# A fused transformer block on one Trainium2 core: a new order of scores and turns inside a head, and the causal mask added by VectorE as it takes each row's maximum

## Chip, cores, metric

One core of a Trainium2 chip runs the whole block in one launch. The metric is the device time of that launch in microseconds (us). Engines by the profile's names: PE (TensorE matmuls), PEld (its weight loads), DVE (VectorE), ACT (ScalarE), POOL (GpSimd), SP (SyncE, which here only issues DMAs).

## What is computed

```python
mod = (silu(c) @ wmod).reshape(4, 6, 1, 512)          # sa, ca, ga, sb, cb, gb
h = layernorm(x) * (1 + ca) + sa                       # x: 4 x 512 x 512
# latent attention, 16 heads, content width 128, rope width 64
scores = einsum('bqhd,bkhd->bhqk', q, k) * scale
scores = where(causal_mask, -inf, scores)              # causal_mask = triu(ones, k=1)
attn = softmax(scores, axis=-1)
out = einsum('bhqk,bkhd->bqhd', attn, v) @ wo
x = x + ga * out
h = layernorm(x) * (1 + cb) + sb
x = x + gb * (top-4-of-16 experts(h) + sigmoid(h @ sh_gate_w) * shared_expert(h))
```

## The kernel before

The program has three parts in order of time: a setup (weights folded per head, stored as `head_w`), attention (a loop over 4 batches of 512 tokens), and the experts. The change touches the setup's constants and the attention; the experts stay as they are.

**Numbers in two halves.** Every fp32 matmul operand is split in a high and a low part, and `three` (L62) issues three matmuls for one product. ACT makes the high part (a copy), DVE the low part (`low`, L905: value minus high part). So `pt_hi` comes from ACT (`probs_high`, L646) and `pt_lo` from DVE (`probs_low`, L919), and the same for `qc_hi`/`qc_lo` and `ctx_hi`/`ctx_lo`.

**A step of a head.** Each batch runs 17 steps k = 0 to 16. Step k works on head k's scores and on head k-1's probabilities. A head has four tiles i = 0 to 3 of 128 queries each; tile i sees (i + 1) x 128 keys. The work, by helper:

- PE `score` (L730): the scores of tile i into PSUM bank `S0 + i`. Between the content part and the rope part one bf16 matmul of the identity and `mask` (L740) adds -1e30 above the diagonal.
- DVE `maxima` (L925): `mx`, the maximum of each row, then `nmx`, the maximum times minus the scale.
- ACT `exps` (L655): `probs` = exp(scale x score + nmx), with the sum of each row (`sums`).
- DVE `normalize` (L933): `rsum`, the reciprocal of the sum, then `probs` times it.
- PE `turn_probs` (L745): the tile of `probs` transposed into bank `PT` or `CT` (banks 6 and 7 in turn), one step later. The turn of tile 1 uses bank 7, in which the context of the head before it lies until DVE has taken `ctx_lo`, and waits for that.
- ACT `probs_high`, DVE `probs_low`: `pt_hi` and `pt_lo` of that tile.
- PE `queries` (L717): the queries of the next head, into banks 0 and 1. DVE `query_rope` (L908) takes them: `qr_full`, `qr_hi`, `qc_lo`. POOL makes `qr_lo`.
- PE `context` (L759): values times probabilities, once all of `pt_lo` is there. ACT takes `ctx_hi` (L683), DVE `ctx_lo` (L976).

**What sets the order.** Each engine has its own list of instructions, written out by hand in a function `step` for each engine (PE L790, ACT L661, DVE L942, POOL L595, and the loads of `head_w` on SP, L540), and runs it strictly in that order; semaphores tie the lists together. Of the 17 steps of a batch, step 0 has no turns, steps 5, 9 and 13 (`out`) also project four heads out and have an order of their own, and step 16 (`tail`) has no scores. The other twelve run the plain loop over the tiles. Steps 14 and 15 are two of these twelve; they also take the statistics of the next batch, and step 15 has no queries.

Before, the plain loop is, for each tile: turn, then scores; on ACT `probs_high`, then `exps`; on DVE `probs_low`, then `maxima`, then `normalize` of the tile before.

**The zeros.** SP stores 5 MB of zeros to `xs` in each batch (L538), right behind the load of `xt` and ahead of the loads of the following heads' weights, on the same queue. Each row it writes is one of `zeros`, 128 numbers (512 bytes) long.

Of the kernel before, what the change touches and what calls it, by code (L numbers as in the profile page):

```python
# [53 lines left out]
NBUF = 3  # L54
WIDTH = [max(256, (i + 1) * P) for i in range(TT)]
# [20 lines left out]
def setup_block(nc, t, d):  # L76

    with ExitStack() as ctx:
# [14 lines left out]
        mask_f = sb("mask_f", [P, P])  # L93
# [247 lines left out]
        def _(dve):  # L341
# [9 lines left out]
            nc.vector.tensor_copy(t["ident_b"][:, :], t["ident"][:, :])  # L351
# [27 lines left out]
def attention_block(nc, t, d):  # L379

    with ExitStack() as ctx:
# [47 lines left out]
        zeros = sb("zeros", [P, P])  # L429
# [95 lines left out]
        def _(sp):  # L525
            def batch(b, last=False):
# [3 lines left out]
                for h in range(2):  # L530
# [7 lines left out]
                sp.dma_start(d["xs"][bass.ds(b * (XS_SLOTS // B * P), XS_SLOTS // B * P)].rearrange("(p s) (c n) -> p (s c) n", p=P, n=P),  # L538
                             zeros[:, :].unsqueeze(1).to_broadcast([P, XS_SLOTS // B * KC, P])).then_inc(blank_stored, 16)
# [91 lines left out]
        def _(act):  # L631
# [29 lines left out]
            def step(b, k, j, first=False, last=False, tail=False, ending=False, out=False):  # L661
# [9 lines left out]
                for i in range(0 if out else TT):  # L671
                    if i == TT - 1 and not last:
                        query_high(b, k + 1, (j + 1) % 2)
                    if not first:
                        probs_high(b, k - 1, i)
                    if not tail:
                        exps(b, k, j % 2, i)
# [30 lines left out]
        def _(pe):  # L708
# [21 lines left out]
            def score(b, k, par, i, first):  # L730
                n = at_head(b, k)
                if i == 0:
# [7 lines left out]
                nc.tensor.matmul(ps[:, S0 + i, i * P:(i + 1) * P], t["ident_b"][:, :], t["mask"][:, :], start=False,  # L740
                                 stop=False, skip_group_check=True)
# [48 lines left out]
            def step(b, k, j, first=False, last=False, tail=False, ending=False, out=False):  # L790
# [11 lines left out]
                for i in range(0 if out else TT):  # L802
                    if i == TT - 1 and not last:
                        queries(b, k + 1, (j + 1) % 2)
                    if not first:
                        turn_probs(b, k - 1, (j - 1) % 2, i, after_out=(j == 1 and i == 0))
                    if not tail:
# [45 lines left out]
        def _(dve):  # L853
# [54 lines left out]
            def query_rope(b, k, par):  # L908
# [6 lines left out]
                nc.vector.tensor_copy(qr_hi[:, par, :], qr_full[:, :]).then_inc(qr_hi_ready, 1)  # L915
                dve.wait_ge(qc_hi_ready, n + 1)
# [8 lines left out]
            def maxima(b, k, par, i):  # L925
                done = at_head(b, k) * TT
                dve.wait_ge(scores_mm, done + (i + 1))
                nc.vector.reduce_max(mx[:, par, i:i + 1], ps[:, S0 + i, 0:(i + 1) * P], AX.X).then_inc(mx_ready, 1)  # L928
# [13 lines left out]
            def step(b, k, j, first=False, last=False, tail=False, ending=False, out=False):  # L942
                if out:
# [8 lines left out]
                    query_rope(b, k + 1, (j + 1) % 2)  # L952
                    probs_low(b, k - 1, 2)
# [3 lines left out]
                for i in range(0 if out else TT):  # L957
                    if i == TT - 1 and not last:
                        query_rope(b, k + 1, (j + 1) % 2)
                    if not first:  # L960
                        probs_low(b, k - 1, i)
                    if not tail:
                        maxima(b, k, j % 2, i)
                        if i > 0:
                            normalize(b, k, j % 2, i - 1)
# [32 lines left out]
            with dve.Fori(0, B) as b:  # L998
# [20 lines left out]
                query_rope(b, 0, 0)  # L1019
                steps(dve, b, step)  # L1020
# [865 lines left out]
```

## Time and profile before

| | |
|---|---|
| three runs | 2289.49, 2291.27, 2291.36 us; median 2291.27 |
| the profiled execution | 2289.07 us, its span 2287.2 us |
| mean granted PE clock | 0.925 |
| PE busy | 1951.1 us (85%), 10164 instructions |
| DVE busy | 1147.5 us (50%), 2620 instructions |
| ACT busy | 607.2 us (27%), 1444 instructions |
| POOL busy | 693.7 us (30%), 685 instructions |
| DMA | 242.37 MB in 128661 packets; 264 GB/s in the first fortieth of the span |
| attention heads | from about 150 to about 1207 us |

Busy shares are averages over the three parts. The table gives what each engine did, not what the time hangs on: for that the order of time within one head must be read. Durations below are in ns or us as printed; a duration of an ACT or DVE instruction overlaps the next one's start by some 0.08 us where nothing is waited for.

### The profile page before, as it was taken

What the parts mean: (1) busy time and instruction counts of PE and PEld (TensorE: products, weight loads), DVE (VectorE), ACT (ScalarE), POOL (GpSimd) and SP (SyncE); (2) the same over time, 40 slices, a digit from 0 to 9 for tenths busy, and PEclk for the clock granted to TensorE, in tenths of its full rate; (3) what the DMA queues carried; (4) which work ended last, traced back from release to release, by engine and by line L of the source; (5) the groups of instructions that cost most, each with busy time, mean ns of one, the idle gap of its engine ahead of it and who ended that gap; (6) DMA issues with size and microseconds to landing.
All of it is one profiled execution on the core that took longest, in us unless ns stands there. A gap on an engine that the chain in (4) does not pass through costs nothing. (4 is left out here: it accounts for less than half of the span.)

```text
span 2287.2 us, 33429 instructions
## 1 busy us (share of the span) xinstructions
PE 1951.1 (85%) x10164; PEld 1633.4 (71%) x10165; DVE 1147.5 (50%) x2620; ACT 607.2 (27%) x1444; POOL 693.7 (30%) x685
## 2 busy tenths in 40 slices
PE   6679996799968999689985999999799999999910
PEld 4357775677756777577774788888699999999900
DVE  3646665466655666456664654443422222222247
ACT  1223332333323333133331111111122322322300
POOL 1231122111131111312113125540544555550066
PEclk8889997899979999699996999999899999999955
DMA  8540012511034001431013414420444444422277
GB/s 264 194 127 28 28 39 79 155 31 32 33 105 135 29 28 39 138 96 35 28 35 135 186 56 147 152 101 5 152 155 154 151 159 154 148 83 73 76 233 238
DMA packets 128661, 242.37 MB, mean 106 GB/s; under 512 B 12377, under 2 KB 55385, under 8 KB 125870
## 3 DMA queue, kind: packets, MB, share of 16 engines
q1 hardware_dynamic: 106568, 163.40, 21.6%
q0 software_dynamic: 13296, 68.17, 8.4%
q10 hardware_dynamic: 8698, 9.51, 1.4%
q8 instruction: 59, 0.97, 0.2%
q14 instruction: 40, 0.33, 0.0%
HBM read 155.29 MB, written 85.75 MB: 105 GB/s over the span
## 5 line engine op out<-in xcount | busy, mean ns | idle before, releaser
L657 ACT ACTIVATE probs<-ps_attn,nmx 128x128 f32<-128x128 f32 (+3 forms) x256 | 135.3, 528 | 462.2 <-DVE nmx L930 460.9
L592 POOL TENSOR_TENSOR qr_lo<-qr_full,qr_hi 128x512 fp32r<-128x512 f32 x64 | 82.3, 1286 | 485.4 <-DVE qr_hi L915 485.4
L64 PE MATMUL ps_routed<-wt_hi,h_tile_hi 128*128 x632 | 211.8, 335 | 10.5 <-DVE h_tile_lo L1723 4.9
L66 PE MATMUL ps_routed<-wt_hi,h_tile_lo 128*128 x632 | 204.7, 324 | 0.0
L65 PE MATMUL ps_routed<-wt_lo,h_tile_hi 128*128 x632 | 204.6, 324 | 0.0
L906 DVE TENSOR_TENSOR pt_lo<-ps_attn,pt_hi 128x128 fp32r<-128x128 f32 (+3 forms) x256 | 123.4, 487 | 84.0 <-ACT pt_hi L651 83.9
L608 POOL TENSOR_TENSOR xt<-xt,gated 128x512 f32<-128x512 f32 x64 | 82.3, 1286 | 262.7 <-DVE gated L989 262.7
L1629 POOL TENSOR_TENSOR wt_lo<-raw,wt_hi 128x704 fp32r<-128x704 f32 (+1 forms) x105 | 156.4, 1521 | 0.0
L1730 DVE TENSOR_TENSOR act<-silu,ps_routed 128x352 f32<-128x352 f32 x79 | 41.3, 522 | 221.7 <-PE ps_routed L66 221.7
L64 PE MATMUL ps_shared<-h_hi,gu_hi 128*128 128x512 f32 x352 | 137.9, 392 | 11.6 <-POOL gu_lo L1206 11.6
L755 PE MATMUL ps_attn<-ident,probs 128*128 128x128 f32 x640 | 109.9, 277 | 43.0 <-DVE ctx_lo L906 38.6
L65 PE MATMUL ps_shared<-h_lo,gu_hi 128*128 128x512 f32 x352 | 137.7, 391 | 0.0
L66 PE MATMUL ps_shared<-h_hi,gu_lo 128*128 128x512 f32 x352 | 137.5, 391 | 0.0
L928 DVE TENSOR_REDUCE mx<-ps_attn 128x1 f32<-128x128 f32 (+3 forms) x256 | 124.0, 484 | 25.6 <-PE ps_attn L66 25.6
L64 PEld LDWEIGHTS ps_routed<-wt_hi,h_tile_hi 128*128 128x128 f32 x632 | 119.8, 190 | 19.8 <-issue 19.8
L1626 POOL CAST wt_hi<-raw 128x704 fp32r<-128x704 f32 (+1 forms) x105 | 69.0, 700 | 186.7 <-PE ps_routed L66 185.6
L755 PEld LDWEIGHTS ps_attn<-ident,probs 128*128 128x128 f32 x640 | 76.3, 141 | 62.6 <-issue 45.8
L65 PEld LDWEIGHTS ps_routed<-wt_lo,h_tile_hi 128*128 128x128 f32 x632 | 119.8, 190 | 0.0
L66 PEld LDWEIGHTS ps_routed<-wt_hi,h_tile_lo 128*128 128x128 f32 x632 | 119.6, 189 | 0.0
L1791 POOL DMA_INDIRECT yk<-scratch_y,slot x64 | 71.9, 1123 | 148.8 <-PEq L1749 129.6
L1735 DVE TENSOR_TENSOR a_lo<-ps_routed,a_hi 128x384 fp32r<-128x384 f32 x79 | 44.1, 558 | 142.9 <-ACT a_hi L1655 142.9
L64 PE MATMUL ps_attn<-kv_hi,qc_hi 128*128 128x256 f32 (+2 forms) x256 | 100.8, 394 | 15.1 <-POOL qr_lo L592 14.9
(255 smaller groups left out, 5218.0 us busy)
## 6 DMA issues: line engine op xcount, KB each, us to landing
raw<-in_w_exp POOLq DMA_DIRECT2D x14, 2176.0 KB, 9.3
head_w_in<-scratch_head_w SPq DMA_DIRECT2D x64, 384.0 KB, 3.0
scratch_xs<-zeros SPq DMA_DIRECT2D x4, 5120.0 KB, 24.3
rows_in<-scratch_xs SPq DMA_DIRECT2D x80, 256.0 KB, 2.6
scratch_y<-y SPq DMA_DIRECT2D x79, 256.0 KB, 2.0
wmod<-in_wmod ACTq DMA_DIRECT2D x6, 1024.0 KB, 7.9
scratch_head_w<-head_w SPq DMA_DIRECT2D x16, 384.0 KB, 2.6
xn<-in_x SPq DMA_DIRECT2D x5, 1024.0 KB, 6.2
```

What stands on the lines that cost most here:

```text
L64: nc.tensor.matmul(out, w_hi, x_hi, start=start, stop=False)
L65: nc.tensor.matmul(out, w_hi, x_lo, start=False, stop=False)
L66: return nc.tensor.matmul(out, w_lo, x_hi, start=False, stop=stop)
L592: nc.gpsimd.tensor_tensor(qr_lo[:, par, :], qr_full[:, :], r32(qr_hi[:, par, :]), ALU.subtract).then_inc(qr_lo_ready, 1)
L608: nc.gpsimd.tensor_tensor(xt[:, tile, :], xt[:, tile, :], gated[:, tile % 2, :], ALU.add).then_inc(x_added, 1)
L657: nc.scalar.activation(probs[:, par, i, 0:(i + 1) * P], ps[:, S0 + i, 0:(i + 1) * P], ACT.Exp, bias=nmx[:, par, i:i + 1], scale=SCALE, acc ...
L755: last = nc.tensor.transpose(ps[:, TURN[i], c * P:(c + 1) * P], probs[:, par, i, c * P:(c + 1) * P], t["ident"][:, :])
L906: nc.vector.tensor_tensor(out, bank, r32(hi), ALU.subtract).then_inc(ready, 1)
L928: nc.vector.reduce_max(mx[:, par, i:i + 1], ps[:, S0 + i, 0:(i + 1) * P], AX.X).then_inc(mx_ready, 1)
L1626: nc.gpsimd.tensor_copy(wt_hi[:, buf, cols], raw[e % 2][:, cols]).then_inc(w_hi_ready, 1)
L1629: nc.gpsimd.tensor_tensor(wt_lo[:, buf, cols], raw[e % 2][:, cols], r32(wt_hi[:, buf, cols]), ALU.subtract).then_inc(w_lo_ready, 1)
L1791: nc.gpsimd.indirect_dma_start(yk[:, i % R, k, :], None, d["y"], bass.IndirectOffsetOnAxis(ap=t["slot"][:, i, k:k + 1], axis=0)).then_inc( ...
```

## The change

1. **Mask.** The bf16 matmul L740 goes. `mask` becomes 128 x 512 (384 columns of zeros, then the triangle), and the maximum is taken by `tensor_tensor_reduce`: it adds the mask to the scores, writes them back to their place in PSUM, and gives the maximum of each row. The wait before it is written with `hold`, which adds a semaphore increment.
2. **Order.** In the plain loop, for the tiles 1 and 2, the scores now come ahead of the turn: on PE `score` before `turn_probs`, on ACT `exps` before `probs_high`, on DVE `maxima` before `probs_low`.
3. **`qc_lo`.** It is taken by a function of its own, `query_low`, and in the plain loop comes behind `pt_lo` of tile 3. In the `out` steps its place stays.
4. **Zeros.** `zeros` is 64 numbers wide, so the store to `xs` writes 256 bytes in a piece.

```diff
+HZ = P // 2
-        mask_f = sb("mask_f", [P, P])
+        mask_f = sb("mask_f", [P, L])
-            nc.vector.tensor_copy(t["ident_b"][:, :], t["ident"][:, :])
-        zeros = sb("zeros", [P, P])
+        zeros = sb("zeros", [P, HZ])
@@ SP
-                sp.dma_start(d["xs"][...].rearrange("(p s) (c n) -> p (s c) n", p=P, n=P),
-                             zeros[:, :].unsqueeze(1).to_broadcast([P, XS_SLOTS // B * KC, P])).then_inc(blank_stored, 16)
+                sp.dma_start(d["xs"][...].rearrange("(p s) (c n) -> p (s c) n", p=P, n=HZ),
+                             zeros[:, :].unsqueeze(1).to_broadcast([P, XS_SLOTS // B * (H // HZ), HZ])).then_inc(blank_stored, 16)
@@ ACT step
+                    score_first = i in (1, 2)
+                    if score_first and not tail:
+                        exps(b, k, j % 2, i)
                     if not first:
                         probs_high(b, k - 1, i)
-                    if not tail:
+                    if not score_first and not tail:
                         exps(b, k, j % 2, i)
@@ PE score
-                nc.tensor.matmul(ps[:, S0 + i, i * P:(i + 1) * P], t["ident_b"][:, :], t["mask"][:, :], start=False,
-                                 stop=False, skip_group_check=True)
@@ PE step
+                    score_first = i in (1, 2)
+                    if score_first and not tail:
+                        score(b, k, j % 2, i, first)
                     if not first:
                         turn_probs(b, k - 1, (j - 1) % 2, i, after_out=(j == 1 and i == 0))
-                    if not tail:
+                    if not score_first and not tail:
                         score(b, k, j % 2, i, first)
@@ DVE
+            def query_low(b, k, par):
+                n = at_head(b, k)
                 dve.wait_ge(qc_hi_ready, n + 1)
                 low(qc_lo[:, par, :], ps[:, QC, :], qc_hi[:, par, :], qc_lo_ready)
...
-                dve.wait_ge(scores_mm, done + (i + 1))
-                nc.vector.reduce_max(mx[:, par, i:i + 1], ps[:, S0 + i, 0:(i + 1) * P], AX.X).then_inc(mx_ready, 1)
+                hold(dve, scores_mm, done + (i + 1), passed)
+                scores = ps[:, S0 + i, 0:(i + 1) * P]
+                nc.vector.tensor_tensor_reduce(scores, scores, t["mask"][:, (TT - 1 - i) * P:], 1.0, MASKED, ALU.add,
+                                               ALU.max, mx[:, par, i:i + 1]).then_inc(mx_ready, 1)
@@ DVE step
+                    score_first = i in (1, 2)
+                    if score_first and not tail:
+                        maxima(b, k, j % 2, i)
                     if not first:
                         probs_low(b, k - 1, i)
-                    if not tail:
+                    if i == TT - 1 and not last:
+                        query_low(b, k + 1, (j + 1) % 2)
+                    if not score_first and not tail:
                         maxima(b, k, j % 2, i)
-                        if i > 0:
-                            normalize(b, k, j % 2, i - 1)
+                    if i > 0 and not tail:
+                        normalize(b, k, j % 2, i - 1)
```

Where the instructions stand now. On DVE, in the first half of a plain step, from `pt_lo` of tile 0 to `pt_lo` of tile 2, before (L906 is `low`, L928 the maximum, L930 `nmx`, L937 `rsum`, L939 the product; the last column is what is written):

```order
L906 TENSOR_TENSOR pt_lo<-ps_attn,pt_hi 128x128
L927 ISA
L928 TENSOR_REDUCE mx<-ps_attn 128x1
L930 TENSOR_SCALAR nmx<-mx 128x1
L906 TENSOR_TENSOR pt_lo<-ps_attn,pt_hi 128x2x128
L927 REGISTER_ALU
L928 TENSOR_REDUCE mx<-ps_attn 128x1
L930 TENSOR_SCALAR nmx<-mx 128x1
L937 RECIPROCAL rsum<-sums 128x1
L939 TENSOR_SCALAR probs<-probs,rsum 128x128
L906 TENSOR_TENSOR pt_lo<-ps_attn,pt_hi 128x3x128
```

The same place with the change, up to `pt_lo` of tile 1 (L910 is now `low`, L936 the masked maximum, L939 `nmx`, L73 the wait with its increment):

```order
L910 TENSOR_TENSOR pt_lo<-ps_attn,pt_hi 128x128
L73 ISA
L936 ISA ps_attn,mx<-ps_attn,mask 128x128
L936 ISA mx 128x1
L939 TENSOR_SCALAR nmx<-mx 128x1
L73 REGISTER_ALU
L936 ISA ps_attn,mx<-ps_attn,mask 128x256
L936 ISA mx 128x1
L939 TENSOR_SCALAR nmx<-mx 128x1
L910 TENSOR_TENSOR pt_lo<-ps_attn,pt_hi 128x2x128
```

Each maximum is now two instructions, the second of which writes `mx` alone, and the maximum of tile 1 stands ahead of `pt_lo` of tile 1. On DVE, the second half of a plain step with the change, from the queries' rope part to the maximum of tile 3 (L916 and L919 are `query_rope`):

```order
L916 TENSOR_TENSOR qr_full<-ps_attn,rope_q 128x512
L503 REGISTER_ALU
L919 CAST qr_hi<-qr_full 128x512
L910 TENSOR_TENSOR pt_lo<-ps_attn,pt_hi 128x4x128
L910 TENSOR_TENSOR qc_lo<-ps_attn,qc_hi 128x512
L73 REGISTER_ALU
L936 ISA ps_attn,mx<-ps_attn,mask 128x512
L936 ISA mx 128x1
```

`pt_lo` of tile 3 and `qc_lo` have changed places; before, `qc_lo` stood first.

## Rows read from the trace of the kernel before

**Rows 1.** Waits inside attention (150 to 1200 us): who waited for whom, total, times, longest.
```profile
PE ps_attn L755 <- DVE ctx_lo L906: 38.6, 48, 2.5
...
DVE mx L928 <- PE ps_attn L66: 25.6, 28, 3.0
```

**Rows 2.** One plain step in order of time: start us, duration us, engine, line.
```profile
840.53 0.69 DVE L906 TENSOR_TENSOR ctx_lo<-ps_attn,ctx_hi 128x512 fp32r<-128x512 f32 x1 [0.61 <-ACT ctx_hi L683]
...
841.65 0.15 DVE L930 TENSOR_SCALAR nmx<-mx 128x1 f32<-128x1 f32 x1
...
842.19 0.38 ACT L651 ACTIVATE pt_hi<-ps_attn 128x256 fp32r<-128x256 f32 x1
...
842.60 0.43 DVE L906 TENSOR_TENSOR pt_lo<-ps_attn,pt_hi 128x256 fp32r<-128x256 f32 x1 [0.80 <-ACT pt_hi L651]
...
842.94 0.42 DVE L928 TENSOR_REDUCE mx<-ps_attn 128x1 f32<-128x256 f32 x1
...
843.58 0.47 ACT L657 ACTIVATE probs<-ps_attn,nmx 128x256 f32<-128x256 f32 x1 [1.01 <-DVE nmx L930]
...
844.05 0.48 ACT L651 ACTIVATE pt_hi<-ps_attn 128x384 fp32r<-128x384 f32 x1
...
844.56 0.56 DVE L906 TENSOR_TENSOR pt_lo<-ps_attn,pt_hi 128x384 fp32r<-128x384 f32 x1 [0.62 <-ACT pt_hi L651]
...
845.03 0.55 DVE L928 TENSOR_REDUCE mx<-ps_attn 128x1 f32<-128x384 f32 x1
...
845.62 0.15 DVE L930 TENSOR_SCALAR nmx<-mx 128x1 f32<-128x1 f32 x1
...
845.69 0.15 DVE L937 RECIPROCAL rsum<-sums 128x1 f32<-128x1 f32 x1
...
845.80 0.58 ACT L657 ACTIVATE probs<-ps_attn,nmx 128x384 f32<-128x384 f32 x1 [1.28 <-DVE nmx L930]
...
846.14 0.68 DVE L912 TENSOR_TENSOR qr_full<-ps_attn,rope_q 128x512 f32<-128x512 f32 x1
...
846.86 0.43 DVE L915 CAST qr_hi<-qr_full 128x512 fp32r<-128x512 f32 x1
...
847.20 0.68 DVE L906 TENSOR_TENSOR qc_lo<-ps_attn,qc_hi 128x512 fp32r<-128x512 f32 x1
...
847.80 0.68 DVE L906 TENSOR_TENSOR pt_lo<-ps_attn,pt_hi 128x512 fp32r<-128x512 f32 x1
...
848.40 0.68 DVE L928 TENSOR_REDUCE mx<-ps_attn 128x1 f32<-128x512 f32 x1
...
848.54 0.50 PE L764 MATMUL ps_attn<-pt_hi,v_hi 128*128 128x512 f32 x1 [0.23 <-DVE pt_lo L906]
...
849.31 0.69 ACT L657 ACTIVATE probs<-ps_attn,nmx 128x512 f32<-128x512 f32 x1 [1.84 <-DVE nmx L930]
...
850.12 0.16 DVE L937 RECIPROCAL rsum<-sums 128x1 f32<-128x1 f32 x1 [0.32 <-ACT probs L657]
...
850.32 0.49 DVE L939 TENSOR_SCALAR probs<-probs,rsum 128x512 f32<-128x512 f32 x1
...
851.41 0.69 DVE L906 TENSOR_TENSOR ctx_lo<-ps_attn,ctx_hi 128x512 fp32r<-128x512 f32 x1 [0.61 <-ACT ctx_hi L683]
```

**Rows 3.** Groups by line and form, attention: count | busy us, mean ns | idle before.
```profile
L740 PE MATMUL ps_attn<-mask,ident_b 128*128 128x128 bf16 x256 | 59.2, 231 | 0.0
...
L657 ACT ACTIVATION_READ_ACCUMULATOR probs<-ps_attn,nmx 128x1 f32 x256 | 49.2, 192 | 0.0
```

**Rows 4.** DMA issues: count, KB each, median us from issue to landing.
```profile
scratch_xs<-zeros SPq DMA_DIRECT2D x4, 5120.0 KB, 24.3
```

**Rows 5.** Timelines of SP and PE in the second batch: its store of zeros, its queries of head 2.
```profile
401.25 1.06 SPq L538 DMA_DIRECT2D scratch_xs<-zeros  x1
...
444.37 0.39 PE L64 MATMUL ps_attn<-q_hi,head_w_in 128*128 128x512 f32 x1
```

**Rows 6.** Step 15: length, busy PE, PEld, DVE, ACT, POOL, PE clock, DMA share, GB/s.
```profile
347.00:358.00 11.00, 7.02 (x43) 5.58 (x43) 7.92 (x26) 4.38 (x13) 0.00 (x0) 1.00 0.14 50
```

More of the change, by code:

```diff
@@ L537, in batch @@
                     x_loaded, 16)
-                sp.dma_start(d["xs"][bass.ds(b * (XS_SLOTS // B * P), XS_SLOTS // B * P)].rearrange("(p s) (c n) -> p (s c) n", p=P, n=P),
-                             zeros[:, :].unsqueeze(1).to_broadcast([P, XS_SLOTS // B * KC, P])).then_inc(blank_stored, 16)
+                sp.dma_start(d["xs"][bass.ds(b * (XS_SLOTS // B * P), XS_SLOTS // B * P)].rearrange("(p s) (c n) -> p (s c) n", p=P, n=HZ),
+                             zeros[:, :].unsqueeze(1).to_broadcast([P, XS_SLOTS // B * (H // HZ), HZ])).then_inc(blank_stored, 16)
                 with sp.Fori(1, NH // 2) as pair:
@@ L959, in step @@
                         query_rope(b, k + 1, (j + 1) % 2)
+                    score_first = i in (1, 2)
+                    if score_first and not tail:
+                        maxima(b, k, j % 2, i)
                     if not first:
                         probs_low(b, k - 1, i)
-                    if not tail:
+                    if i == TT - 1 and not last:
+                        query_low(b, k + 1, (j + 1) % 2)
+                    if not score_first and not tail:
                         maxima(b, k, j % 2, i)
-                        if i > 0:
-                            normalize(b, k, j % 2, i - 1)
+                    if i > 0 and not tail:
+                        normalize(b, k, j % 2, i - 1)
                 if not tail:
@@ L1019, in _ @@
                 query_rope(b, 0, 0)
+                query_low(b, 0, 0)
                 steps(dve, b, step)
@@ L1035, in block_kernel @@
             sa("eps", [P, 1])
-            sa("ident_b", [P, P], BF16)
-            sa("mask", [P, P], BF16)
+            sa("mask", [P, L], BF16)
             sa("rope_q", [P, L])
@@ L1063, in shape_constants @@
         "slot_starts": np.tile(np.arange(0, N, P, dtype=np.float32), (P, 1)),
-        "mask": np.triu(np.full((P, P), MASKED, np.float32), 1),
+        "mask": np.concatenate([np.zeros((P, L - P), np.float32), np.triu(np.full((P, P), MASKED, np.float32), 1)], axis=1),
         "rope_q": np.concatenate([cos, cos, sin, sin]),
```

## The prediction

> **What bounds the kernel now.** I read the busy shares first and set them aside, since they average three parts. Then the waits inside attention, then one plain step in order of time, and there I looked for the closed path that sets the step's length.
>
> The waits show PE stopping in 48 steps ahead of a turn until DVE has taken `ctx_lo`, 38.6 us in all [rows 1]. It would be easy to conclude that PE is the bound, and that both parts of the change (less work for PE, scores put into that wait) pay in full. The step in order of time says otherwise [rows 2]. Start at `ctx_lo`, 840.53, and follow what each instruction had to wait for:
>
> - `ctx_lo` 840.53, then `pt_lo` of tile 0 and the maximum of tile 0; `nmx` at 841.65, 1.12 later. ACT takes the exponential, and only behind it `pt_hi` of tile 1, at 842.19, although its turn was done earlier. DVE takes `pt_lo` of tile 1 at 842.60.
> - the same once more for tile 1: `pt_lo` of tile 2 at 844.56.
> - then maximum 2, `rsum`, `qr_full` 846.14, `qr_hi` 846.86, `qc_lo` 847.20, and `pt_lo` of tile 3 at 847.80.
> - PE starts the context at 848.54, and the next `ctx_lo` starts at 851.41.
>
> The path closes: 2.07 + 1.96 + 3.24 + 0.74 + 2.87 = 10.88 us, the whole step. DVE and ACT make 7.27 of it, and of PE's work only the context (with `ctx_hi`) lies on it. Scores, mask, turns and queries lie beside it. So the forecast is the length of this path under the new lists. There are 48 plain steps (12 a batch).
>
> **The mask's matmul goes.** 256 of them, 59.2 us busy [rows 3]; beside the path in the plain steps, hidden by DVE and ACT: 0. If that cover were gone, they would be worth at most the 59.2. Where PE is what a maximum waits for, the matmul is on the path. That is 28 of the 256 maxima [rows 1]: the 16 of the four first steps and one in each of the 12 `out` steps. At each something like half of its 0.23 us goes (matmuls overlap), about 0.14, so 28 x 0.14 = 4 us less.
>
> **The maximum becomes two instructions.** I call r what one maximum now takes longer, from its start to the start of `nmx`. The trace has no DVE instruction that adds, writes to PSUM and gives a maximum. Its streaming I take as equal to the old one's: a DVE instruction over 384 elements takes 0.56 with two inputs and 0.55 as a maximum (844.56 and 845.03 in [rows 2]). What remains is the second instruction. The nearest row is DVE's own small ones, which follow each other every 0.07 (845.62, 845.69 in [rows 2]); ACT's reading of its accumulator, 0.192 long, is the upper end [rows 3]. As nothing excludes that a result in PSUM ends sooner than one in SBUF, the lower end is below nothing, -0.03. I take 0.08, near the row of the same engine. The increment that `hold` adds stands behind a short instruction only at the maximum of tile 1; the trace does not show it there, so it lies between 0, hidden, and the 0.07 of a small instruction; I take 0.05, nearer to the one row there is, and call it s.
>
> **The new order, walked along the path** [rows 2], from `ctx_lo` = 0:
>
> - `nmx` of tile 0 at 1.12 + r. The maximum of tile 1 follows at once (0.07), its exponential 0.64 + r later (842.94 to 843.58), and now `pt_hi` of tile 1 stands behind that: 0.47 (843.58 to 844.05). `pt_lo` of tile 1 follows 0.41 later (842.19 to 842.60): 1.12 + 0.07 + 0.64 + 0.47 + 0.41 = 2.71 + 2r + s, where it was 2.07.
> - `pt_lo` 0.34 (842.60 to 842.94), `rsum` and `probs` of tile 0 0.39 (845.69 to 846.14 is 0.45 for twice the width): maximum 2 at 3.44. Its exponential 0.77 + r later (845.03 to 845.80), then `pt_hi` of tile 2 0.58 behind it, and `pt_lo` of tile 2 0.51 later (844.05 to 844.56): 5.30 + 3r + s, where it was 4.03.
> - Maximum 2 no longer follows, so 0.47 to `rsum`, 0.45 to `qr_full`, 0.72 to `qr_hi`, and then, with `qc_lo` moved away, 0.34 to `pt_lo` of tile 3: 7.28 + 3r + s, where it was 7.27.
>
> The order and the moved `qc_lo` cancel: scores first costs 0.64 twice, which is 1.28, and what no longer stands ahead of `pt_lo` of tile 3 gives 0.67 for the maximum with `nmx` and 0.60 for `qc_lo`. The step becomes 10.89 + 3r + s.
>
> A second path is new, by which `qc_lo` is late next: `pt_lo` of tile 3 at 7.28, `qc_lo` 0.60, maximum 3 after 0.60 more, its exponential 0.91 + r later (848.40 to 849.31), `rsum` 0.81 later (850.12), `probs` 0.20, and `ctx_lo` behind it after 0.41: 7.28 + 0.60 + 0.60 + 0.91 + 0.81 + 0.20 + 0.41 = 10.81 + 4r + s. The longer of the two decides; at r = 0.08 both give 11.18 with s. That is 0.30 more than 10.88. PE's wait at the turn does vanish, but PE then waits longer ahead of the context: its scores end earlier, and `pt_lo` does not.
>
> **Sum.** 40 ordinary plain steps: 40 x 0.30 = +12.0. The eight of steps 14 and 15 hang on the second path, since the statistics stand between: 0.32 + 0.05 each, +3.0 (`qc_lo` ahead of maximum 3 adds 0.6 in step 14, and its absence in step 15 gives as much back). The 28 places fed by PE: -4, and r and s on the 16 of them where the maximum itself is on the path (12 `out` steps, one in each first step), 16 x 0.13 = +2: -2. Setup: a mask of 256 KB for 64, at the 264 GB/s of the table at most 0.7, taken as +0.5. POOL's list is as before and its `qr_lo` is due only at the next head. Together **+13.5** on the profiled execution's 2289.1, which is 2302.6. That execution lies 2.2 below the median of the three runs; on the median the same sum gives 2304.8. I put the forecast between the two, at **2304**.
>
> **The zeros.** The store takes 24.3 us to land [rows 4]. It is issued at 401.25, the weights of head 2 come behind it on the same queue, and PE needs them at 444.37 [rows 5], 43 us later, less the load's own time. So a store up to about 1.6 times as long costs nothing, and I cost it at nothing. With pieces of half the size, the ends are 24.3 (bytes decide) and 48.6 (pieces decide); nearer to the first, since a piece has bytes to move too.
> The page "DMA: Bandwidth & Descriptors" (Specifications) of the Trainium skill speaks against this edit: below 512 bytes a transfer falls short of the line rate and is done as read, modify, write. No row of the trace stores such pieces; by that rule the store comes to the 48.6 end, and the time is that of rival 3.
>
> **The rivals.**
>
> 1. *PE is the bound after all; faster.* If the turn's wait were on the path, its 38.6 would go, and the 4 of the mask: 2289.1 - 42.6 = 2247. It decides only if the path of `pt_lo` gets shorter than PE's own list, about 10.88 less its waits, 38.6 / 48 = 0.80 at the turn [rows 1] and 0.23 at the context (848.54 in [rows 2]), so 9.9. For it: PE is busy nearly all the time. Against it: the sum of 10.88 closes without PE's scores.
> 2. *The second instruction costs next to nothing; no change.* With s = 0 the sum is 40 x (0.01 + 3r) + 8 x 4r + 16r - 4 + 0.5 = -3 + 168r. For r between -0.01 and 0.04 that is between -5 and +4, so 2284 to 2293 on the profiled execution, the middle, on the median, 2291. For it: such an instruction reads nothing, while `nmx` does.
> 3. *The store of zeros holds up head 2; slower.* At 48.6 us it ends at 450, where 441 would do (444.37 less some 3 for the load itself): 9 late in each of three batches, 27 on top of the forecast, 2331. In the first batch the weights are needed later after the store. It decides from a store of 40 us on. Against it: the old store moves 5 MB in 24.3 us, so its bytes alone already fill most of the time.
> 4. *The masked maximum streams at half rate; much slower.* 128 elements take 0.13 (0.42 to 0.55 to 0.68 in [rows 2]), so the four maxima get 0.13 x (1 + 2 + 3 + 4) = 1.3 longer, and 48 steps 62: 2366. The page "Vector Engine (DVE) Microarchitecture Reference" (section 7, Points that are easy to get wrong) of the Trainium skill says that the instruction shape with an accumulator runs at half rate when both sources are non-bf16 and in SBUF. Here one source is PSUM and the mask is bf16, so by its letter it doesn't apply.
>
> A slower PE clock from longer waits is not among them: a step with PE busy 7.02 of 11 us kept 1.00 [rows 6], and the new steps keep PE busier.
>
> **How the numbers follow.** Chances: the forecast's mechanism 0.63, rival 1 0.08, rival 2 0.14, rival 3 0.10, rival 4 0.05. The forecast's own range, with r to 0.19 and s to 0.07, ends at 40 x (0.76 - 0.07 + 0.07) + 8 x 0.83 = 37, so 2328; below, it goes over into rival 2, whose middle and upper half the range takes in. It is 2288 to 2332, the upper end from rival 3; outside lie rivals 1 and 4, and tails. The measurement can tell 0.2%, about 4.6 us, from no change. Faster by more: rival 1 and r below -0.01, 0.10. Within: rival 2 and the lowest edge of the forecast, 0.15. Slower by more: 0.75.
>
> **What the changed profile would show.** Right: plain steps of 11.1 to 11.3 us between starts of `ctx_lo`; `pt_lo` of tile 1 2.9 behind `ctx_lo`; the wait of the turn for `ctx_lo` gone and PE idle 1.5 us or more ahead of the context; a small DVE instruction behind each masked maximum, with `nmx` 0.08 later than before. Wrong: plain steps under 10.8; the wait ahead of the context no longer than it was; queries of head 2 waiting for a DMA; or masked maxima whose length at 256, 384 and 512 elements differs from 0.42, 0.55 and 0.68 by more than 0.05.

## The result, and the profile after

| | before | with the change |
|---|---|---|
| median (runs) | 2290.38 us (4) | 2323.27 us (4; 2322.09 to 2324.13) |
| ratio, 95% interval | | 1.0149 (1.0137 to 1.0162): slower |
| profiled execution; its span | 2289.07; 2287.2 | 2322.66; 2320.5 |
| mean granted PE clock | 0.925 | 0.917 |
| ordinary plain step, between starts of `ctx_lo` | 10.88 | 11.33 |

The profiled executions differ by 33.6 us; the forecast was +13.5, so the change cost 2.5 times what was forecast. The busy times of the page, with the change:

```profile
PE 1938.0 (84%) x9908; PEld 1642.3 (71%) x9909; DVE 1166.9 (50%) x2875; ACT 603.9 (26%) x1444; POOL 693.2 (30%) x685
```

PE has 256 matmuls and 13 us less to do, DVE 255 recorded instructions and 19 us more, and neither tells the 33.6. The waits inside attention (150 to 1250 us: total, times, longest), which answer to [rows 1]:

```profile
PE ps_attn L765 <- DVE pt_lo L910: 95.8, 64, 2.7
...
DVE ps_attn L936 <- PE ps_attn L67: 25.4, 28, 3.7
...
PE ps_attn L756 <- DVE ctx_lo L910: 13.0, 8, 1.8
```

The 48 waits at the turn, 38.6 us, have become 8 of 13.0. But PE now stands for 95.8 us ahead of the context (L765), where it stood 25.4 in the trace of before. The wait has moved, and grown. The 28 places where a maximum waits for PE still wait 25.4 us (before: 25.6).

One plain step in order of time, the same place in a step as [rows 2]:

```profile
241.48 0.69 DVE L910 TENSOR_TENSOR ctx_lo<-ps_attn,ctx_hi 128x512 fp32r<-128x512 f32 x1
...
242.29 0.29 DVE L936 CUSTOM_DVE_ANT_0 ps_attn<-ps_attn,mask 128x128 f32<-128x128 f32 x1
242.50 0.14 DVE L936 DVE_READ_ACCUMULATOR2_ANT mx<- 128x1 f32 x1
242.67 0.15 DVE L939 TENSOR_SCALAR nmx<-mx 128x1 f32<-128x1 f32 x1
242.92 0.43 DVE L936 CUSTOM_DVE_ANT_0 ps_attn<-ps_attn,mask 128x256 f32<-128x256 f32 x1
...
243.44 0.15 DVE L939 TENSOR_SCALAR nmx<-mx 128x1 f32<-128x1 f32 x1
244.50 0.42 DVE L910 TENSOR_TENSOR pt_lo<-ps_attn,pt_hi 128x256 fp32r<-128x256 f32 x1 [0.91 <-ACT pt_hi L651]
...
245.03 0.29 DVE L948 TENSOR_SCALAR probs<-probs,rsum 128x128 f32<-128x128 f32 x1
245.28 0.57 DVE L936 CUSTOM_DVE_ANT_0 ps_attn<-ps_attn,mask 128x384 f32<-128x384 f32 x1
...
245.94 0.15 DVE L939 TENSOR_SCALAR nmx<-mx 128x1 f32<-128x1 f32 x1
247.21 0.56 DVE L910 TENSOR_TENSOR pt_lo<-ps_attn,pt_hi 128x384 fp32r<-128x384 f32 x1 [1.12 <-ACT pt_hi L651]
...
249.21 0.68 DVE L910 TENSOR_TENSOR pt_lo<-ps_attn,pt_hi 128x512 fp32r<-128x512 f32 x1
249.81 0.68 DVE L910 TENSOR_TENSOR qc_lo<-ps_attn,qc_hi 128x512 fp32r<-128x512 f32 x1
...
249.94 0.50 PE L765 MATMUL ps_attn<-pt_hi,v_hi 128*128 128x512 f32 x1 [1.68 <-DVE pt_lo L910]
...
250.40 0.69 DVE L936 CUSTOM_DVE_ANT_0 ps_attn<-ps_attn,mask 128x512 f32<-128x512 f32 x1
...
252.82 0.69 DVE L910 TENSOR_TENSOR ctx_lo<-ps_attn,ctx_hi 128x512 fp32r<-128x512 f32 x1
```

Read it against the forecast's walk. The masked maximum streams at the old rate (0.29, 0.43, 0.57, 0.69 where it was 0.28, 0.42, 0.55, 0.68), and `nmx` comes 0.38 behind the start at 128 elements and 0.66 at 384, where it was 0.32 and 0.59: r is 0.06 to 0.07. The maximum of tile 1 starts 0.25 after `nmx` (242.67 to 242.92), not 0.07 + 0.05. That of tile 2 starts 0.25 after the product of tile 0 (245.03 to 245.28), where a maximum behind that product starts 0.21 after it in e2 below, which has the plain maximum. `pt_lo` of the tiles 1, 2 and 3 come at +3.02, +5.73 and +7.73, and `ctx_lo` 3.61 behind the last, as before. So the path is the one that was forecast, 0.15 longer.

That is not the whole of it. Some steps are longer with the same lists. (The step behind step 5 is step 6; an interval between two `ctx_lo` is named by the step that the second belongs to.) In batches 2 and 4 the step behind step 5 takes 12.87 us and the two behind step 9 take 11.92 and 11.87. The context of the step behind step 5, first in batch 1, where it takes 11.33, then in batch 2:

```profile
238.62 0.50 PE L765 MATMUL ps_attn<-pt_hi,v_hi 128*128 128x512 f32 x1 [1.77 <-DVE pt_lo L910]
```

```profile
525.32 0.68 PE L765 MATMUL ps_attn<-pt_hi,v_hi 128*128 128x512 f32 x1 [1.76 <-DVE pt_lo L910]
...
526.23 0.52 PE L65 MATMUL ps_attn<-pt_hi,v_hi 128*128 128x384 f32 x1
...
529.10 0.60 ACT L686 ACTIVATE ctx_hi<-ps_attn 128x512 fp32r<-128x512 f32 x1 [1.57 <-PE ps_attn L771]
529.73 0.69 DVE L910 TENSOR_TENSOR ctx_lo<-ps_attn,ctx_hi 128x512 fp32r<-128x512 f32 x1 [1.48 <-ACT ctx_hi L686]
```

The windows of the same stretch of the step in batch 1, of the long one in batch 2, and of what follows the long one (length, then busy us of PE, PEld, DVE, ACT, POOL, then PE clock, DMA share, GB/s):

```profile
234.30:245.30 11.00, 9.23 (x56) 7.88 (x55) 8.24 (x29) 4.87 (x14) 1.28 (x1) 1.00 0.12 37
```

```profile
521.00:532.00 11.00, 9.24 (x49) 7.92 (x48) 7.55 (x25) 4.15 (x12) 1.27 (x1) 0.84 0.13 36
532.00:544.00 12.00, 10.31 (x63) 8.78 (x62) 8.58 (x28) 5.53 (x17) 1.28 (x1) 1.00 0.12 34
```

From the context's start to `ctx_lo` it takes 4.41 us (525.32 to 529.73), against 2.88 in the step shown before (249.94 to 252.82): 1.53 more, which is the 12.87 less 11.33. The granted clock of this stretch is 0.84, which is a third of it at the lower level (1.2 GHz). No other engine was late. This is what the prediction had ruled out. What tells the two steps apart is not in these rows: the wait (1.77 and 1.76) and PE's busy time (9.23 and 9.24 of 11 us, the second with 49 matmuls for 56, since they run slower) are the same, and the clock is 1.00 in one and 0.84 in the other.

Where the 34.1 us up to the last `ctx_lo` came from, by differences of these intervals between the two traces: 21.4 from the 36 intervals behind plain steps other than 14 and 15 (36 x 0.45 = 16.2, and 5.3 from the long ones), 0.5 from the `out` steps, 4.3 from step 14, 1.4 from step 15, 0.8 from the tails, and 5.8 from the four starts of batches, 2.0 of it before the first `ctx_lo`.

The store of zeros, on the page, lands in 27.3 us, against 24.3 [rows 4]; with 512 bytes in a piece and all else of the new order it took 23.9.

```profile
scratch_xs<-zeros SPq DMA_DIRECT2D x4, 5120.0 KB, 27.3
```

### The profile page after: what moved, and what is told of

It is laid out like the page before. It is cut to its first block and busy times, and to the rows that moved or that the text cites. A ratio compares the mean times of both kernels' runs of the same rounds, so it can differ in the third digit from the quotient of the medians.

```text
span 2320.5 us, 33428 instructions
## 1 busy us (share of the span) xinstructions
PE 1938.0 (84%) x9908; PEld 1642.3 (71%) x9909; DVE 1166.9 (50%) x2875; ACT 603.9 (26%) x1444; POOL 693.2 (30%) x685
## 5 line engine op out<-in xcount | busy, mean ns | idle before, releaser
L910 DVE TENSOR_TENSOR pt_lo<-ps_attn,pt_hi 128x128 fp32r<-128x128 f32 (+3 forms) x256 | 123.1, 486 | 110.7 <-ACT pt_hi L651 110.7
L936 DVE CUSTOM_DVE_ANT_0 ps_attn<-ps_attn,mask 128x128 f32<-128x128 f32 (+3 forms) x256 | 126.5, 494 | 31.9 <-PE ps_attn L67 25.4
L765 PE MATMUL ps_attn<-pt_hi,v_hi 128*128 128x512 f32 x64 | 34.1, 533 | 95.8 <-DVE pt_lo L910 95.8
## 6 DMA issues: line engine op xcount, KB each, us to landing
scratch_xs<-zeros SPq DMA_DIRECT2D x4, 5120.0 KB, 27.3
```

The source lines that it names most:

```text
L910: nc.vector.tensor_tensor(out, bank, r32(hi), ALU.subtract).then_inc(ready, 1)
L936: nc.vector.tensor_tensor_reduce(scores, scores, t["mask"][:, (TT - 1 - i) * P:], 1.0, MASKED, ALU.add, ALU.max, mx[:, par, i:i + 1]).then ...
```

## The experiments

Each was timed beside the kernel before on the same chip; e9 and e10 ran on another chip than the other eight (the kernel before took 2289.20 there, and 2287.57 beside e6 and e8). The ordinary step is the interval that most of the 36 have. Medians, ratios with their 95% intervals:

| kernel | median us | ratio | ordinary step us |
|---|---|---|---|
| e1, the order alone | 2299.99 | 1.0044 (1.0030 to 1.0058) | 10.93 |
| e2, the order and `hold` | 2303.89 | 1.0068 (1.0051 to 1.0085) | 11.05 |
| e3, masked maximum in the old order | 2300.91 | 1.0049 (1.0033 to 1.0066) | 11.09 |
| e4, the change with more PE work | 2314.28 | 1.0114 (1.0097 to 1.0130) | 11.33 |
| e5, before without the mask's matmul | 2288.18 | 0.9999 (0.9989 to 1.0008) | 10.89 |
| e6, the change, `qc_lo` back | 2382.57 | 1.0412 (1.0394 to 1.0429) | 12.4 to 13.5 |
| e7, turns spread, mask on PE | 2271.90 | 0.9918 (0.9891 to 0.9945) | 10.34 |
| e8, turns spread, masked maximum | 2239.28 | 0.9785 (0.9768 to 0.9801) | 9.86 |
| e9, e8 with `qc_lo` before a product | 2211.37 | 0.9658 (0.9642 to 0.9675) | 9.37 |
| e10, e6 with more PE work | 2338.29 | 1.0215 (1.0198 to 1.0232) | 11.92 |

### Its parts, one by one: e1, e2, e3, e5

**e1** is the change with the mask back on PE and zeros of 128 numbers, so only the order and the place of `qc_lo` are new.

```diff
@@ against the change: PE score
+                nc.tensor.matmul(ps[:, S0 + i, i * P:(i + 1) * P], t["ident_b"][:, :], t["mask"][:, :], start=False,
+                                 stop=False, skip_group_check=True)
@@ DVE maxima
-                hold(dve, scores_mm, done + (i + 1), passed)
-                scores = ps[:, S0 + i, 0:(i + 1) * P]
-                nc.vector.tensor_tensor_reduce(scores, scores, t["mask"][:, (TT - 1 - i) * P:], 1.0, MASKED, ALU.add,
-                                               ALU.max, mx[:, par, i:i + 1]).then_inc(mx_ready, 1)
+                dve.wait_ge(scores_mm, done + (i + 1))
+                nc.vector.reduce_max(mx[:, par, i:i + 1], ps[:, S0 + i, 0:(i + 1) * P], AX.X).then_inc(mx_ready, 1)
```

> The kernel before with the new order and the moved qc_lo alone; the mask stays on TensorE, the maximum stays one instruction, the zeros stay 128 wide. Path theory: the order and the moved qc_lo cancel, so an ordinary plain step stays 10.9 us between starts of ctx_lo (10.85 to 10.95), step 14 gets some 0.6 longer and step 15 as much shorter. TensorE's two waits fall together in one, ahead of the context, of about 1.1 us against 1.7 in the changed kernel; if that is still short enough for the full clock, the time is 2288 to 2293. Clock theory (the clock falls wherever the wait ahead of the context is longer than before, also here): steps of 12 to 13 us turn up after such a wait, and the time is 2295 to 2302. Rival (the order itself is what costs): ordinary steps of 11.2 us or more, 2305 or more.

Measured 2299.99. The ordinary steps are 10.93 long, 0.05 more than before, so the cancelling of the walk (0.01 forecast) holds within 0.04. Step 14 is 0.6 longer, as forecast; step 15 is only 0.2 shorter, not 0.6. Step 4 of each batch is 11.28: there the maximum of tile 1 starts 0.45 behind `nmx` and not 0.10, 1.4 us in all. But 48 plain steps at 0.05 make 2.4 us, and the kernel is 10.7 us slower than the 2289.34 beside it. The time is one that the clock theory gave, though the steps of 12 to 13 us that it named did not come. Of its profiled execution, 5.0 us are lost before the first `ctx_lo`. About 2.3 of them lie ahead of the first head, in code that was not edited (`kv_lo` starts at 143.32, before at 141.00). Behind that, two windows show a lower clock:

```profile
166.00:176.00 10.00, 8.28 (x42) 6.65 (x41) 7.37 (x23) 4.11 (x12) 1.27 (x1) 0.91 0.14 41
176.00:186.00 10.00, 9.20 (x53) 7.46 (x52) 6.30 (x20) 4.15 (x12) 0.48 (x1) 0.92 0.12 39
```

The same stretch had a clock of 1.00 before.

**e2** is e1 with `hold` in place of the plain wait ahead of each maximum, nothing else.

> As the one before, and the wait ahead of each maximum is written with hold, as in the changed kernel: a wait and a semaphore increment of its own; the maximum is still one instruction without the mask. It measures the increment alone. Theory: 0.18 us where it stands behind a short instruction (the maximum of tile 1, behind nmx), some 0.04 where it stands behind one of half a microsecond, so ordinary steps 0.2 to 0.3 us longer than with the order alone, near 11.15, and the time 9 to 14 us above that kernel. Rival (the increment is free and the 0.18 belongs to the two-instruction maximum): steps as with the order alone.

Measured 2303.89, 3.9 above e1 where 9 to 14 were expected; ordinary steps 11.05, 0.12 more than e1 and not 0.2 to 0.3. From `nmx` of tile 0 to the maximum of tile 1, e1 and then e2:

```profile
244.58 0.15 DVE L940 TENSOR_SCALAR nmx<-mx 128x1 f32<-128x1 f32 x1
244.68 0.42 DVE L938 TENSOR_REDUCE mx<-ps_attn 128x1 f32<-128x256 f32 x1
```

```profile
251.57 0.15 DVE L940 TENSOR_SCALAR nmx<-mx 128x1 f32<-128x1 f32 x1
251.78 0.42 DVE L938 TENSOR_REDUCE mx<-ps_attn 128x1 f32<-128x256 f32 x1
```

0.10 against 0.21: the increment costs 0.11 behind a short instruction, and the step shows all of it. The price s had been bounded by 0.07. With the masked maximum the gap is 0.25, which is 0.18 over the 0.07 of the walk: 0.03 come with the order (e1's 0.10), 0.11 with the increment, 0.04 with the masked maximum.

**e3** is the change with the old order: masked maximum, `hold` and narrow zeros stay (with 128-wide zeros too little SBUF is left beside the wide mask).

```diff
@@ ACT, PE and DVE step
-                    score_first = i in (1, 2)
+                    score_first = False
@@ DVE step
                     if i == TT - 1 and not last:
                         query_rope(b, k + 1, (j + 1) % 2)
+                        query_low(b, k + 1, (j + 1) % 2)
...
-                    if i == TT - 1 and not last:
-                        query_low(b, k + 1, (j + 1) % 2)
```

> The changed kernel with the order of before in the plain loop and qc_lo back ahead of pt_lo of tile 3: mask and maximum on VectorE, hold, 64-wide zeros, old order. Path theory: no maximum stands behind a short instruction here, so the increment hides but for some 0.04 each; three maxima lie on the path at 0.07 each: ordinary steps 11.1 to 11.25, time 2300 to 2308 without clock drops. TensorE's waits stay split in two (ahead of the turn and of the context), each under 1.2 us, so the clock theory expects no more low-clock stretches than before. Rival (the masked maximum is what makes all of the 33 us): 2315 or more.

Measured 2300.91; ordinary steps 11.09, 0.21 more than before, which is three masked maxima on the path at 0.07. In the old order no maximum stands behind a short instruction, and `hold` costs nothing.

That closes the plain step: 10.88, plus 0.05 (order, e1), plus 0.12 (`hold`, e2), plus 0.28 is 11.33. The 0.28 are the change less e2, and stand already at `pt_lo` of tile 3, to 0.01 (+7.46 in e2, 257.91 less 250.45; +7.73 in the change): three masked maxima at 0.06 to 0.07 each, and 0.04 twice, by which those of the tiles 1 and 2 start later than a plain one.

**e5** is the kernel before without L740. The causal mask is left out of the computation.

```diff
-                nc.tensor.matmul(ps[:, S0 + i, i * P:(i + 1) * P], t["ident_b"][:, :], t["mask"][:, :], start=False,
-                                 stop=False, skip_group_check=True)
```

> The kernel before without the mask's matmul and with nothing in its place, so the causal mask is left out of the computation. Path theory: TensorE's scores are beside the path in the plain steps, so these stay 10.88 us between starts of ctx_lo; only the 28 maxima that wait for TensorE gain, 4 us in all: 2284 to 2289. TensorE's waits get longer by some 0.5 us a step; where the clock theory adds low stretches, up to 2295. Rival (the mask's matmuls are on the path): steps of 10.3 us, 2255 to 2265.

Measured 2288.18 beside 2287.57, ratio 0.9999 (0.9989 to 1.0008), steps 10.89. The 59.2 us of matmuls were worth nothing in the plain steps, and in the whole time not the 4 us that the prediction credited. Rival 1, PE as the bound, is out. Part of the credit is in the trace all the same. The intervals from batch 2 to 3 and from 3 to 4 are 0.5 and 0.8 shorter than before at nearly the same granted clocks, and from `kv_lo` to the first `ctx_lo` it takes 31.2 us for 31.9; with four starts that is 2 to 3 us. The `out` steps gained 0.1 in all. The rest went the other way outside the edit: `kv_lo` of the first batch starts 2.6 us later (143.56 for 141.00), and the tails are 1.0 longer at a lower clock.

### The clock: e4, e6, e10

**e4** is the change with PE work put into the new wait: in plain steps other than the first of a batch the content part of the scores of tile 3 is issued twice (the second starts the bank anew, so the result stays). It adds work and takes none away.

```diff
+                if twice:
+                    three(nc, out, qc_hi[:, par, q], qc_lo[:, par, q], kv_hi[:, keys], kv_lo[:, keys], True, True)
                 three(nc, out, qc_hi[:, par, q], qc_lo[:, par, q], kv_hi[:, keys], kv_lo[:, keys], True, False)
```

> The changed kernel in which TensorE does the content part of the scores of tile 3 twice in the plain steps but the first of a batch: 0.7 us of work that gives the same numbers, put into the time in which it waits ahead of the context. Path theory alone: the added work is hidden in the 1.7 us of waiting, the time stays 2323. Clock theory (a wait of 1.7 us and above ahead of the context lets the granted clock fall, and the context behind it runs at half speed): with the wait cut to 1.0 the low stretches inside the heads go, the steps of 12.9 and 11.9 us become 11.3, and the time falls by 5 to 12 us, to 2311 to 2318. Rival: TensorE's work is on the path, 40 steps get 0.7 longer, 2350.

Measured 2314.28, 9.0 us faster than the change, with 18 us more PE busy. All 36 ordinary intervals are 11.32 to 11.36, the long ones are gone, the start of the first batch is 2.3 earlier, and the wait ahead of the same context as above is 1.09 and not 1.76:

```profile
523.04 0.51 PE L767 MATMUL ps_attn<-pt_hi,v_hi 128*128 128x512 f32 x1 [1.09 <-DVE pt_lo L912]
...
525.91 0.69 DVE L912 TENSOR_TENSOR ctx_lo<-ps_attn,ctx_hi 128x512 fp32r<-128x512 f32 x1
```

So the clock costs about 9 us of the change's 33, and PE work put into the wait takes it away. The edit shortens the wait and adds activity at once, and no run separates the two. Of the 2.3 at the start, 0.5 lie ahead of the first head (`kv_lo` at 140.76 for 141.28), where nothing was edited.

**e6** is the change with `qc_lo` back ahead of `pt_lo` of tile 3, to see what the order costs without its relief.

```diff
                     if i == TT - 1 and not last:
                         query_rope(b, k + 1, (j + 1) % 2)
+                        query_low(b, k + 1, (j + 1) % 2)
...
-                    if i == TT - 1 and not last:
-                        query_low(b, k + 1, (j + 1) % 2)
```

> The changed kernel with qc_lo back ahead of pt_lo of tile 3; order, masked maximum and zeros as changed. Path theory: pt_lo of tile 3 starts 0.60 later, and with it the context: ordinary steps 11.9 to 12.0 us against 11.33, 48 steps 24 to 30 us more, and TensorE waits 2.3 us ahead of each context, so low-clock stretches are more: 2345 to 2375. Rival (qc_lo's place is of no account): 2323.

Measured 2382.57, above the 2345 to 2375 expected: its steps are 12.4 to 13.5, not 11.9 to 12.0. One of them, in rows and in its window:

```profile
246.71 0.54 PE L765 MATMUL ps_attn<-pt_hi,v_hi 128*128 128x512 f32 x1 [2.36 <-DVE pt_lo L910]
...
250.37 0.60 ACT L686 ACTIVATE ctx_hi<-ps_attn 128x512 fp32r<-128x512 f32 x1 [2.06 <-PE ps_attn L771]
251.01 0.69 DVE L910 TENSOR_TENSOR ctx_lo<-ps_attn,ctx_hi 128x512 fp32r<-128x512 f32 x1 [1.97 <-ACT ctx_hi L686]
```

```profile
242.00:254.00 12.00, 9.64 (x52) 8.42 (x51) 7.34 (x25) 4.87 (x14) 1.26 (x1) 0.86 0.12 34
```

PE waits 2.36 us, then runs the context at the lower level, and 4.30 pass to `ctx_lo` for 2.88.

**e10** is e6 with the extra work of e4.

> The kernel of the run with qc_lo back ahead of pt_lo of tile 3 (2382.6), with the content part of the scores of tile 3 issued twice in the plain steps, about 0.7 us of PE work a step more, in a wait. Theory of the clock: the low stretches inside the heads go and the ordinary steps show the path alone, 11.9 to 12.0 us, so about 2314 + 37 x 0.62 = 2337, between 2332 and 2348, faster by some 40 us for more work. Rival, the path itself is 12.4 to 13.4 long (qc_lo costs more in its old place than its 0.60): the time stays at 2375 or more, or rises by up to 30. If part of the low stretches stays, it lies between, 2348 to 2375, and the steps without a low stretch tell the path.

Measured 2338.29, 44 us faster for more work. The ordinary steps are 11.92, within the 11.9 to 12.0 of the path (only step 2 of each batch is 12.5), and the window of the same stretch reads:

```profile
242.00:254.00 12.00, 10.31 (x59) 8.77 (x59) 8.71 (x29) 4.87 (x14) 1.27 (x1) 1.00 0.12 33
```

So in e6 some 44 us are the clock, and what e10 has over e4, 24 us, is the path: 11.92 - 11.33 = 0.59 a step, which is the 0.60 that the prediction gave for `qc_lo`'s place.

### Another order: e7, e8, e9

If the step is a closed path through DVE, ACT and context, no turn's result should stand behind an exponential that waits, and the context's inputs should be ready while PE still has other work. So the scores of a tile stand one turn ahead everywhere, and the queries go last, into the wait ahead of the context. PE: turn 0, scores 0, scores 1, turn 1, scores 2, turn 2, scores 3, turn 3, queries, context. ACT: `probs_high` and `exps` of each tile in turn, then `qc_hi`. DVE by a written list ("p" `probs_low`, "m" `maxima`, "n" `normalize`, "qr" `query_rope`, "ql" `query_low`).

```diff
@@ PE step
                 for i in range(0 if out else TT):
-                    if i == TT - 1 and not last:
-                        queries(b, k + 1, (j + 1) % 2)
-                    score_first = i in (1, 2)
-                    if score_first and not tail:
+                    if i >= 1 and not tail:
                         score(b, k, j % 2, i, first)
                     if not first:
                         turn_probs(b, k - 1, (j - 1) % 2, i, after_out=(j == 1 and i == 0))
-                    if not score_first and not tail:
+                    if i == 0 and not tail:
                         score(b, k, j % 2, i, first)
+                if not out and not last:
+                    queries(b, k + 1, (j + 1) % 2)
@@ DVE step
+                    plan = ["p0", "m0", "m1", "n0", "p1", "m2", "n1", "p2", "m3", "p3", "qr", "n2", "ql", "n3"]
```

**e7** has this order with the mask on PE (as in e1), **e8** with the masked maximum.

> The kernel before (mask on TensorE, one-instruction maximum, qc_lo apart) with another order of the plain loop: TensorE T0 S0 S1 T1 S2 T2 S3 T3, the next queries, the context (T turns, S scores); ScalarE pt_hi and exponential of each tile in turn, then the queries; VectorE pt_lo 0, max 0, max 1, product 0, pt_lo 1, max 2, product 1, pt_lo 2, max 3, pt_lo 3, rope part of the queries, product 2, qc_lo, product 3, ctx_lo. Path theory: with the queries' VectorE work behind pt_lo of tile 3 the path from ctx_lo to the context shrinks below TensorE's own work of 9.9 us a step, and TensorE becomes the bound: ordinary steps 9.8 to 10.1, the time 2235 to 2255, and no low-clock stretches inside the heads. Rival (the path is something else): steps of 10.9 or more, 2291 or more.

> The changed kernel with the order of e7. Path theory: where TensorE is the bound, the mask's matmuls are on the path and taking them off pays 0.14 a tile, while the second instruction on VectorE is hidden: ordinary steps 9.3 to 9.6, the time 2215 to 2235, some 20 us below e7. Rival (VectorE's two-instruction maximum and the increment bind first): steps at or above those of e7, 2240 or more.

Measured 2271.90 and 2239.28, steps 10.34 and 9.86, each about 0.4 above the middle of what was expected, and both times outside their ranges. Both beat the kernel before; that PE would be the bound came true but for one wait: in most steps PE is busy except for 0.40 us ahead of the scores, 9.94 and 9.46 us. In this order the kernel with the masked maximum is 32.6 us faster, though in the old one the matmul was worth nothing (e5) and the masked maximum cost 12 us (e3). The ordinary steps make 0.48 each of it, four matmuls' worth. Of the 28.9 us by which the last `ctx_lo` comes earlier, 13.4 lie between the batches, where e7 takes 90 us a time and the kernel before 86; why is open. What the 0.40 us are stands in e8's trace, POOL's and PE's rows among DVE's:

```profile
244.57 1.29 POOL L592 TENSOR_TENSOR qr_lo<-qr_full,qr_hi 128x512 fp32r<-128x512 f32 x1 [8.57 <-DVE qr_hi L917]
244.60 1.48 DVE L946 TENSOR_SCALAR probs<-probs,rsum 128x384 f32<-128x384 f32 x1
246.00 0.68 DVE L908 TENSOR_TENSOR qc_lo<-ps_attn,qc_hi 128x512 fp32r<-128x512 f32 x1
...
246.81 0.38 PE L65 MATMUL ps_attn<-kv_hi,qc_hi 128*128 128x256 f32 x1 [0.40 <-DVE qc_lo L908]
```

The product of tile 2 takes 1.48 us where it takes 0.42 in the kernel before, exactly while POOL makes `qr_lo`.

**e9** is e8 with two entries of the list changed about:

```diff
-                    plan = [..., "p3", "qr", "n2", "ql", "n3"]
+                    plan = [..., "p3", "qr", "ql", "n2", "n3"]
```

> The order with all turns spread between the scores and the masked maximum (2239.3), with one place changed on DVE: qc_lo ahead of the division of tile 2, not behind it. In the trace without this the product probs of tile 2 (128x384) takes 1.48 us where it takes 0.42 in the kernel before, exactly while POOL makes qr_lo (244.57 to 245.86), and qc_lo comes behind it at 246.00, for which PE waits 0.40. Theory of POOL: the two get in each other's way; qc_lo, which reads PSUM, runs beside qr_lo unharmed, the product comes when POOL is nearly done, PE's wait of 0.40 goes, and ordinary steps fall from 9.86 to 9.4 to 9.6 us: 2218 to 2230. Rival, the product is long for a reason of its own (its place behind the cast, or its data): it stays 1.48 wherever it stands, ctx_lo comes later, and steps stay at 9.8 or more: 2237 to 2250.

Measured 2211.37, ratio 0.9658 (0.9642 to 0.9675), below the expected 2218, steps 9.37. The product is short again, with `qc_lo`, which reads PSUM, beside POOL in its place:

```profile
238.78 1.29 POOL L592 TENSOR_TENSOR qr_lo<-qr_full,qr_hi 128x512 fp32r<-128x512 f32 x1 [8.00 <-DVE qr_hi L917]
239.16 0.69 DVE L908 TENSOR_TENSOR qc_lo<-ps_attn,qc_hi 128x512 fp32r<-128x512 f32 x1 [0.45 <-ACT qc_hi L644]
...
239.95 0.42 DVE L946 TENSOR_SCALAR probs<-probs,rsum 128x384 f32<-128x384 f32 x1
```

```profile
240.00:249.40 9.40, 9.40 (x59) 8.30 (x57) 8.42 (x29) 5.14 (x14) 1.31 (x2) 1.00 0.14 45
```

The last row is a window of one step: PE is busy 9.40 of 9.40 us. Here PE is the bound of a step, with no wait left. This version beats both kernels, by 3.4% and by 4.8% (2211.37 to 2323.27).

## Why the prediction was right in direction and short in size

Of the chances, 0.75 stood on slower, and it was. The size is 33.6 for 13.5 on the profiled execution. That 2323.27 lies inside 2288 to 2332 is luck: the range reached so far up for r to 0.19 and for a slow store, and neither came; what filled it was a larger s and the clock, which had been ruled out.

1. **The closed path** through DVE, ACT and the context: right. The walk gives the times of all three `pt_lo` to 0.06 once r and s have their measured values (2.71 + 0.14 + 0.18 = 3.03 for 3.02; 5.69 for 5.73; 7.67 for 7.73).
2. **The mask's matmul** at 0 in the plain steps: right (e5). The 4 us credited at the 28 places fed by PE: mis-sized. e5's trace has 2 to 3 of them at the starts of batches and 0.1 in the `out` steps, and its time shows none.
3. **r**: 0.07 for 0.08, right. The streaming at the old rate: right, so rival 4 is out. The page "Vector Engine (DVE) Microarchitecture Reference" (section 7) of the Trainium skill has half rate for two non-bf16 sources in SBUF; here one source is PSUM and the other bf16, so its case does not arise, and the 0.43 for 256 elements shows no half rate.
4. **s**: mis-sized. 0.05 was taken and 0.07 was the upper bound, by the row of two small instructions without any wait. The gap measured 0.18 more than the 0.07 of the walk: 0.03 from the order, 0.11 from the increment (e2), 0.04 from the masked maximum. And "only at the maximum of tile 1" was wrong: that of tile 2 stands behind the short product of tile 0 and starts 0.04 later with the mask. This, less the 0.03 by which three r came out smaller, makes most of the 0.15 by which 11.33 exceeds 11.18: 6 us over the 40 steps.
5. **The order and `qc_lo` cancel**: right to 0.04 (e1), and `qc_lo`'s 0.60 is confirmed (e10). In step 14 +1.06 was measured for +0.97. In step 15 the return of 0.6 did not come: +0.25 at full clock, where -0.23 was forecast. There `pt_lo` of tile 3 had not stood behind `qc_lo` but had waited 0.77 for `pt_hi` (353.06 in the trace of before), so there was nothing to give back; 2 us.
6. **"A slower PE clock from longer waits is not among them"**: this step failed, and it is the largest miss. The argument took one step with PE busy 7.02 of 11 us at a clock of 1.00 [rows 6] as a licence for all. That step had waits of 1.69 and 1.66, as long as the change's, and kept the clock. The step behind it, in the same trace, did not: PE waits 2.52 there and the clock is 0.70 (rows below). So the trace of before already had both cases. With the change the same wait and the same busy time (1.77 and 9.23, 1.76 and 9.24) went with 1.00 in one batch and 0.84 in another. The price is the 9.0 us between the change and e4: 5.1 in the long steps, 2.3 before the first `ctx_lo`, 1.5 in the tails.
7. **The zeros** at nothing: right. Rival 3 wanted 40 us; the store landed in 27.3, with PE's queries of head 2 waiting for no DMA. The page "DMA: Bandwidth & Descriptors" (Specifications) of the Trainium skill has pieces under 512 bytes short of the line rate; the direction agrees: 12% longer, where rival 3 has double.
8. **Rival 2**: out, r and s both cost.

From the trace of the kernel before, PE ahead of the context of step 15, then the first turn of step 16 and the window of step 16:

```profile
353.80 0.50 PE L764 MATMUL ps_attn<-pt_hi,v_hi 128*128 128x512 f32 x1 [1.66 <-DVE pt_lo L906]
...
358.63 0.74 PE L755 MATMUL ps_attn<-ident,probs 128*128 128x128 f32 x5 [2.52 <-DVE ctx_lo L906]
```

```profile
357.80:366.60 8.80, 5.26 (x21) 4.12 (x21) 2.55 (x6) 1.99 (x4) 0.00 (x0) 0.70 0.00 0
```

Of the 20.6 us between 34.1 and 13.5, 6.0 are the longer gaps and the order in the plain steps, 9.0 the clock, 2.0 step 15, 0.3 step 14. The other 3.3 lie at the starts of the batches, in the `out` steps and the tails, for which -1.5 was forecast (-4, +2, +0.5) and +1.8 is left; I did not take them apart further.

What stays open is what brings the low clock. In the change, step 6 of every batch has a wait of 1.76 or 1.77 ahead of the context, and only those of the batches 2 and 4 are long; e10 kept 1.00 with waits of about 1.60 to 1.70 in its ordinary steps. e4 and e10 show that more PE work in the wait ends it, not whether by the shorter wait or by the work.

## What to carry to other kernels

A wait that moves on PE is not neutral even when the path stays: price what PE does behind it at the lower clock as a rival of its own, and if other PE work can be put there, put it there. Price an extra semaphore instruction by its neighbour: here it was free behind a long instruction and 0.11 us behind a short one, and in a closed path it is paid in every step. An edit that takes work off an engine that is not on the path yields nothing until the order puts it there: the same masked maximum cost 12 us in the old order, and in a better one it came with 33 less, 0.48 of it in each ordinary step.

## What the runs showed that I had not expected

- **DVE and POOL.** `probs` times `rsum`, both in SBUF, took 1.48 us beside POOL's `qr_lo` and 0.42 otherwise. It started 0.03 behind POOL's and ended 0.22 behind POOL's end (246.08, 245.86), so it seems to have waited for all of it; over the whole trace of e8 the form's mean was 1214 ns against 420 in e9. Work from PSUM beside it was not touched: `qc_lo` took 0.69 beside `qr_lo` in e9, and 0.68 in e8, where it stands behind it. The page "SBUF — State Buffer" (SBUF: two separate sides) of the Trainium skill says that DVE and GpSimd share a port pair by an exclusive lock held for a whole instruction; these rows agree.
- **More work, less time.** Three extra matmuls a plain step made the change 9 us faster and e6 44 us faster.
- **Half-size pieces** cost a store of 5 MB 3 us (24.3 to 27.3), not a factor.
